# Edge softmax of a graph network with each node's score split into a power of two and a factor in the gathered fp16 row; products of the first stage reordered

**Profiler page.** One profiled execution on the slowest core, in us unless ns is written; L12 is line 12 of the kernel. 1 busy time (PEld: TensorE's weight loads), 2 busy tenths in 40 slices (PEclk: granted clock), 3 DMA queues, 4 the chain that ended last, 5 costly groups with the idle time before them and its releaser, 6 DMA issues. The chain is left out here.

```text
span 3709.3 us, 50808 instructions
## 1 busy us (share of the span) xinstructions
PE 3231.3 (87%) x14540; PEld 2633.0 (71%) x14540; DVE 2369.0 (64%) x5951; ACT 1273.4 (34%) x3021; POOL 2112.9 (57%) x2088
## 2 busy tenths in 40 slices
PE   4888599999999999999996658888888888888888
PEld 2444378888888888888886547677777776767777
DVE  5656555656565656565633467787777877778774
ACT  2453133333333333333332123334343433333332
POOL 1224375656565656565611376777777767676760
PEclk7989799999999999999997579999999998989999
DMA  4334333333333333333312133333333333333330
GB/s 140 95 82 162 108 108 101 111 100 111 100 111 99 112 99 112 100 111 100 112 39 91 46 100 84 90 97 93 96 94 94 97 89 92 91 89 95 91 91 9
DMA packets 221171, 356.30 MB, mean 96 GB/s; under 512 B 48496, under 2 KB 163130, under 8 KB 221111
## 3 DMA queue, kind: packets, MB, share of 16 engines
q0 software_dynamic: 86400, 236.97, 23.1%
q1 hardware_dynamic: 132201, 116.06, 10.6%
q10 hardware_dynamic: 2510, 2.56, 0.2%
HBM read 304.20 MB, written 51.25 MB: 96 GB/s over the span
## 5 line engine op out<-in xcount | busy, mean ns | idle before, releaser
L1609 POOL DMA_INDIRECT ring<-htab,idx x900 | 1011.8, 1124 | 268.1 <-issue 267.8
L397 POOL DMA_INDIRECT ring<-xtab,idx x900 | 944.8, 1050 | 272.8 <-issue 272.1
L1313 ACT ACTIVATE h<-ps,bn 128x250 f32<-128x250 f32 x800 | 401.0, 555 | 931.1 <-PE ps L1118 746.3
L1939 PE MATMUL ps<-ring,kT_all 128*125 128x257 f32 x1800 | 435.9, 404 | 48.0 <-DVE kT_all L2174 48.0
L1939 PEld LDWEIGHTS ps<-ring,kT_all 128*125 128x125 f32 x1800 | 358.8, 201 | 120.3 <-DVE kT_all L2174 58.2
L2088 ACT ACTIVATE h<-ps,cols 128x250 f32<-128x250 f32 x400 | 160.6, 467 | 788.3 <-PE ps L1983 787.7
L2002 PE MATMUL ps<-W,h 128*125 128x256 f32 x1600 | 412.3, 407 | 6.5 <-ACT h L2088 6.5
L1983 PE MATMUL ps<-uT,W 128*128 128x250 f32 x1600 | 403.7, 401 | 0.0
L1118 PE MATMUL ps<-h,W 128*128 128x250 f32 x1600 | 372.6, 375 | 18.6 <-ACT h L1313 18.6
L1246 PE MATMUL ps<-Wo,h 128*125 128x256 f32 x1600 | 380.4, 381 | 3.7 <-ACT h L1313 1.2
L1118 PE MATMUL ps<-uT,W 128*128 128x250 f32 x1600 | 379.1, 379 | 1.8 <-ACT h L1313 1.8
(11 more groups left out here) (324 smaller groups left out, 4182.2 us busy)
## 6 DMA issues: line engine op xcount, KB each, us to landing
ring<-xtab,idx POOLq DMA_INDIRECT x900
ring<-htab,idx POOLq DMA_INDIRECT x900, 2.8
htab<-hrow SPq DMA_DIRECT2D x25, 252.0 KB
xtab<-Wo SPq DMA_DIRECT2D x25, 250.0 KB
nslow_d<-zeros SPq DMA_DIRECT2D x25, 250.0 KB
base<-nslow_d SPq DMA_DIRECT2D x25, 250.0 KB
xin<-in_x SPq DMA_DIRECT2D x25, 250.0 KB
xT<-xnT_d SPq DMA_DIRECT2D x25, 250.0 KB, 3.2
```

The lines of the kernel that those rows point to most:

```text
L397: pool.indirect_dma_start(ring16[:, u, c, 0:2 * D], None, xtab, bass.IndirectOffsetOnAxis(ap=idx[:, u, c:c + 1], axis=0)).then_inc(b_rows[ ...
L1313: act.activation(target[:, m, :], ps[bank][:, m * D:m * D + TP], ACT.Relu, bias=bn[:, layer, 1, 2 * e + m:2 * e + m + 1], scale=bn[:, laye ...
L1609: pool.indirect_dma_start(ring[:, u, c, :], None, htab, bass.IndirectOffsetOnAxis(ap=idx[:, u, c:c + 1], axis=0)).then_inc(c_rows[u], 16)
L1939: last = pe.matmul(ps[u][0:T, 0:D + 1], big[:, u, c, :], ring[:, u, c, 0:D + 1], start=(c == 0), stop=(c == CH - 1))
```

**Timings so far.**

- time, median of 3: 3697.87 us (3693.31 to 3712.1)
- profiled execution: 3711.07 us, span 3709.3 us, mean granted clock 0.922
- PE busy: 3231.3 us (87%)
- PEld busy: 2633.0 us (71%)
- DVE busy: 2369.0 us (64%)
- ACT busy: 1273.4 us (34%)
- POOL busy: 2112.9 us (57%)
- DMA: 356.30 MB, mean 96 GB/s

**Reference program.**

```python
h = h_dir * h_mag                                  # (nodes, 256)
scores = h_src @ a_s + h_tgt @ a_t                 # one per edge
mx = jnp.maximum(segment_max(scores, tgt), -1e9)
ex = jnp.exp(scores - mx[tgt])
se = segment_sum(ex, tgt)
attn_weights = ex / (se[tgt] + 1e-10)
agg = segment_sum(h_src * attn_weights[:, None], tgt)
h_combined = h + agg                               # then mapped into the ball, mixer, experts
```

**Patch.** The second stage also makes, per node, an fp16 row pair. The score is divided into k times ln 2, k a whole number, and a rest; the 256 values and the one are multiplied by exp(rest) times 1024, and stored as two fp16 parts, high and low (2 x 257), followed by k as fp16: 516 fp16 values in `htab16`, as many bytes as the f32 row. The last stage gathers these rows, works on one-hot, maxima and shifts in fp16 with the chunk index innermost, makes all 18 chunks' exponentials in one instruction into fp16 (exp of ln 2 times the whole-numbered difference), and multiplies by the high and the low rows in fp16, so 36 one-pass products a tile instead of 18 f32 ones. The shift is copied to an fp16 tile of edge size first (`widen`). The mask needs no pass of its own, for a missing edge's exponent is far below. In the first stage `dots(k - 1)` comes after both tiles of pair k, with two buffers for keys and values by turns.

```diff
@@ first stage
                 for k in range(PAIRS):
                     keys_values(k, 0)
-                    if k:
-                        dots(k - 1)
                     keys_values(k, 1)
                     for p in turn_at.get(k, ()):
                         turn(p)
+                    if k:
+                        dots(k - 1)
...
-                    wait(act, a_dots, t - 1)
-                    act.copy(kc[:, u, :], ps[2 * u][0:T, :]).then_inc(a_k, 1)
+                    wait(act, a_dots, t - 3)
+                    act.copy(kc[i % 2][:, u, :], ps[2 * u][0:T, :]).then_inc(a_k, 1)
...
                 for k in range(PAIRS):
                     sum_squares(k, 0)
+                    sum_squares(k, 1)
+                    deviations(k)
                     for p in turn_at.get(k, ()):
                         copy_turned(p)
-                    sum_squares(k, 1)
-                    deviations(k)
@@ second stage, VectorE
+                    dve.tensor_scalar(smp[:, 8, :], scores, 1.0 / LN2, ROUND, ALU.mult, ALU.add).then_inc(b_pow, 1)
+                    dve.tensor_scalar(smp[:, 8, :], smp[:, 8, :], ROUND, None, ALU.subtract).then_inc(b_pow, 1)
+                    dve.tensor_copy(h16[:, :, 2 * ROW16], smp[:, 8, :]).then_inc(b_pow, 1)
+                    dve.scalar_tensor_tensor(smp[:, 9, :], smp[:, 8, :], -LN2_HIGH, scores, ALU.mult, ALU.add)\
+                        .then_inc(b_pow, 1)
+                    dve.scalar_tensor_tensor(smp[:, 9, :], smp[:, 8, :], -LN2_LOW, smp[:, 9, :], ALU.mult, ALU.add)\
+                        .then_inc(b_pow, 1)
+                def scaled_rows(p):
+                    wait(dve, b_ve, p + 1)
+                    dve.tensor_scalar(hv[:, :, D], smp[:, 10, :], VALUE_SCALE, None, ALU.mult).then_inc(b_hv, 1)
+                    dve.scalar_tensor_tensor(smp[:, 11, :], smp[:, 10, :], VALUE_SCALE, smp[:, 3, :], ALU.mult, ALU.mult)\
+                        .then_inc(b_hv, 1)
+                    for u in range(2):
+                        dve.tensor_scalar(tmpp[:, u, :], tmpp[:, u, :], smp[:, 11, u:u + 1], None, ALU.mult)\
+                            .then_inc(b_hv, 1)
+                def rows_low(p):
+                    wait(dve, b_hi, p + 1)
+                    dve.tensor_tensor(h16[:, :, ROW16:2 * ROW16], hv, h16[:, :, 0:ROW16], ALU.subtract).then_inc(b_low, 1)
@@ second stage, ScalarE and SyncE
+                def value_exp(p):
+                    act.activation(smp[:, 10, :], smp[:, 9, :], ACT.Exp).then_inc(b_ve, 1)
+                def rows_high(p):
+                    act.copy(h16[:, :, 0:ROW16], hv).then_inc(b_hi, 1)
+                    sp.dma_start(pair_rows(htab16, p), h16[:, :, :]).then_inc(b_h16s, 16)
@@ last stage
-                        ring[:, u, c, :], None, htab,
+                        ring16[:, u, c, 0:2 * ROW1], None, htab16,
...
                 def weighted_sums(i, u):
                     for c in range(CH):
-                        last = pe.matmul(ps[u][0:T, 0:D + 1], big[:, u, c, :], ring[:, u, c, 0:D + 1],
-                                         start=(c == 0), stop=(c == CH - 1))
+                        pe.matmul(ps[u][0:T, 0:ROW16], edge_p[:, u, c, :], ring16[:, u, c, 0:ROW16],
+                                  start=(c == 0), stop=False)
+                        last = pe.matmul(ps[u][0:T, 0:ROW16], edge_p[:, u, c, :], ring16[:, u, c, ROW16:2 * ROW16],
+                                         start=False, stop=(c == CH - 1))
...
+                def widen(i, u):
+                    act.copy(edge_base, col(ps[3][:, P:P + T], CH)).then_inc(c_wide, 1)
                 def edge_exp(i, u):
-                    for c in range(CH):
-                        act.activation(big[:, u, c, :], ps[3][:, P:P + T], ACT.Exp,
-                                       bias=ring[:, u, c, D + 1:D + 2]).then_inc(c_E, 1)
+                    act.activation(edge_p[:, u, :, :].rearrange("p c d -> p d c"), edge[:, u, :, :], ACT.Exp,
+                                   bias=bits[:, 0:1], scale=LN2).then_inc(c_E, 1)
...
-                    dve.tensor_tensor(hot[:, u, :, :], col(relw[:, bass.ds(t * CH, CH)], T),
-                                      mid(iota[:, :], CH), ALU.is_equal).then_inc(c_hot, 1)
+                    dve.tensor_tensor(edge[:, u, :, :], edge_iota, mid(relw[:, bass.ds(t * CH, CH)], T),
+                                      ALU.is_equal).then_inc(c_hot, 1)
...
-                    dve.tensor_tensor(big[:, u, :, :], hot[:, u, :, :], col(hk[:, u, :], T), ALU.mult)\
+                    dve.tensor_tensor(edge[:, u, :, :], edge[:, u, :, :], mid(hk16[:, u, :], T), ALU.mult)\
                         .then_inc(c_V, 1)
-                    dve.tensor_reduce(vm[:, u, :], big[:, u, :, :].rearrange("p c d -> p d c"), AX, ALU.max)\
-                        .then_inc(c_vm, 1)
+                    dve.tensor_reduce(vm[:, u, :], edge[:, u, :, :], AX, ALU.max).then_inc(c_vm, 1)
...
                 def edge_weights(i, u):
-                    dve.scalar_tensor_tensor(big[:, u, :, :], big[:, u, :, :], FAR, hot[:, u, :, :],
-                                             ALU.min, ALU.mult).then_inc(c_P, 1)
+                    dve.tensor_tensor(edge[:, u, :, :], edge[:, u, :, :], edge_base, ALU.subtract).then_inc(c_P, 1)
```

More of the change, by code:

```diff
@@ L48 @@
 FAR = 9.0
+LN2 = 0.6931471805599453
+LN2_HIGH = 0.693359375
+LN2_LOW = -2.12194440e-4
+ROUND = 12582912.0
+SCORE_LIMIT = 600.0
+EDGE_FLOOR = 60.0
+VALUE_SCALE = 1024.0
+EDGE_BITS = 14
+ROW16 = D + 1
 def col(ap, n):
@@ L98, in gps_kernel @@
         htab = nc.dram_tensor("htab", (N, ROW1), F32).ap()
+        htab16 = nc.dram_tensor("htab16", (N, 2 * ROW1), F16).ap()
         hbase_d = nc.dram_tensor("hbase_d", (N, D), F32).ap()
@@ L113, in gps_kernel @@
             .rearrange("p (u c d) -> p u c d", u=2, c=CH)
-        hot = sb("hot", [P, 2, CH, T], F16)
+        hot_flat = sb("hot", [P, 2 * CH * T], F16)
+        hot = hot_flat[:, :].rearrange("p (u c d) -> p u c d", u=2, c=CH)
         big = kT_all[:, 0:2 * CH * T].rearrange("p (u c d) -> p u c d", u=2, c=CH)
         srcw = sb("srcw", [P, NT * CH], I32)
-        relw = sb("relw", [P, NT * CH])
+        relw = sb("relw", [P, NT * CH], F16)
         idx = sb("idx", [P, 2, CH], I32)
@@ L121, in gps_kernel @@
         ones16 = sb("ones16", [P, 1], F16)
-        zeros = sb("zeros", [P, 512])
+        zeros = sb("zeros", [P, 2 * ROW16])
         iota = sb("iota", [P, T])
@@ L131, in gps_kernel @@
         nbound = sb("nbound", [P, 1])
+        nshift = sb("nshift", [P, 1])
+        lowest = sb("lowest", [P, 1])
+        bits = sb("bits", [P, 1])
+        low_all = sb("low_all", [T, NT])
+        hk16 = sb("hk16", [P, 2, CH], F16)
+        h16 = sb("h16", [T, 2, 2 * ROW1], F16)
         Wr = sb("Wr", [P, KD, EX])
@@ L334, in gps_kernel @@
         wide = v_all[:, :, :].rearrange("p t d -> p (t d)")
-        kc = wide[:, 3840:4864].rearrange("p (u d) -> p u d", u=2)
-        vc = wide[:, 4864:5888].rearrange("p (u d) -> p u d", u=2)
+        spare = hot_flat[0:T, 0:4096].bitcast(F32)
+        kc = [wide[:, 3840:4864].rearrange("p (u d) -> p u d", u=2), spare[:, 0:1024].rearrange("p (u d) -> p u d", u=2)]
+        vc = [wide[:, 4864:5888].rearrange("p (u d) -> p u d", u=2), spare[:, 1024:2048].rearrange("p (u d) -> p u d", u=2)]
         vr = [late[0:T, :], acc[:, :, :].rearrange("p u d -> p (u d)")]
@@ L708, in score_bound @@
                     f_step(dve.tensor_scalar(nbound[:, :], hbound[:, :], -1.0, None, ALU.mult))
+                    f_step(dve.tensor_scalar(nshift[:, :], hbound[:, :], 1.0 / LN2, ROUND + EDGE_FLOOR + 4.0, ALU.mult, ALU.add))
+                    f_step(dve.tensor_scalar(nshift[:, :], nshift[:, :], ROUND, None, ALU.subtract))
+                    f_step(dve.tensor_scalar(lowest[:, :], nshift[:, :], -1e9 / LN2, None, ALU.add))
+                    f_step(dve.memset(bits[:, :], EDGE_BITS * LN2))
+                    f_step(dve.memset(h16[:, :, 2 * ROW16 + 1:2 * ROW1], 0.0))
                 def window_flag():
@@ L823, in dots @@
                         for q in range(4):
-                            last = pe.matmul(ps[6][:, q * P:q * P + P], vc[:, u, q * P:q * P + P],
-                                             kc[:, u, q * P:q * P + P], start=False, stop=False,
+                            last = pe.matmul(ps[6][:, q * P:q * P + P], vc[i % 2][:, u, q * P:q * P + P],
+                                             kc[i % 2][:, u, q * P:q * P + P], start=False, stop=False,
                                              skip_group_check=True)
@@ L1047, in gps_kernel @@
         b_hs = sem("b_h_stored")
+        b_pow = sem("b_power_steps")
+        b_ve = sem("b_value_exp")
+        b_hv = sem("b_scaled_rows")
+        b_hi = sem("b_rows_high")
+        b_low = sem("b_rows_low")
+        b_h16s = sem("b_rows_stored")
         b_kc = sem("b_k_v_copied")
@@ L1051, in gps_kernel @@
         xnp = lay[0:T, :].rearrange("p (u d) -> p u d", u=2)
```

(100 more changed lines are left out.)

48 lines of the change are left out of this document (24 added, 24 removed).

**Forecast.** No engine alone was taken to set the last loop, but a circle through several. Gains of 144 us there, 15 in its prologue and 25 in the first stage, less 10 in the middle loop, gave minus 174: 3525 us, range 3445 to 3610.

**After the run.** New time over old: 1.0286, so slower.

| | before | after |
|---|---|---|
| time, median | 3700.76 us (4 runs, 3693.31 to 3712.1) | 3807.53 us (4 runs, 3805.33 to 3809.98) |
| span of the profiled execution | 3709.3 us | 3805.7 us |
| mean granted clock | 0.922 | 0.896 |
| PE, DVE, ACT, POOL busy | 87, 64, 34, 57% | 80, 56, 43, 52% |

The ratio is 1.0286 (95% interval 1.0258 to 1.0314): the change makes the kernel 2.9% slower, where 3525 us had been forecast.

The account below looks back on a forecast made before the run.

Parts of the forecast that it names:

- the circle: Last loop: gather, landing, product, reduction, about eight expert products, weighted sums, gather; 6.6 us shorter, from 62 to 56 us a turn.
- a contiguous reduction instead of a strided one: Last loop, VectorE: the strided reduction of 4.3 us becomes contiguous, an estimated 2.4 us.
- The product ahead of the maxima: Last loop: the product ahead of the reduction becomes 1 us shorter.
- The fp16 passes: Last loop's weighted sums: 36 passes at about 0.14 us instead of 242 ns, 5.0 us a tile instead of 8.7.
- GpSimd's floor of 54 us: Last loop: 36 gathers of 1.12 us plus 0.3 us issue, 27 us a tile with index copy, 54 us a turn.
- later dots with doubled buffers: First stage, where TensorE idles 108 of 400 us: they should recover about 25 us.
- new row work: Middle loop, TensorE 99% busy: row work on ScalarE and VectorE costs 10 us by delayed hand-overs.
- The strongest way to the other side: Handshakes stall the middle loop 4 us a turn, 100 us; GpSimd and clock limit last-loop gain to 50 us: 3750 us.
- the sum: Whole kernel: last loop, its prologue, first stage and middle loop together give minus 174 us.
- the forecast of the last stage: Gains of 144 us in the last loop (6 us times 24 turns) and 15 us in its prologue.

**Why the prediction was wrong.**

The prediction was a gain of 174 us, to 3525 us. The kernel got 107 us slower.

- **The main cause, and the failed step: the exponential was left out.** The prediction drew the last loop as a circle of gather, landing, product, reduction, eight expert products, weighted sums, and said that no engine alone sets it. ScalarE's part of that loop was given no term, though the diff turned the exponential from 18 instructions with 125 elements in a row each (4.70 us a tile) into one that writes 2250 fp16 values with a step of 125 (10.05 us a tile, 4.5 ns an element). ScalarE works its list in order, so the copy of the router's weights and the tanh stood behind it: TensorE waited 12.1 us a turn for the former and 5.5 us for the exponential itself. The turn grew from 61.9 to 68.2 us, the last stage by 145.5 us. With only the step moved from the write to the read, the kernel took 3558.44 us (exponential 4.31 us); with no step in it and a step in TensorE's load instead, 3554.86 us (2.17 us). With that last kernel's exponential repeated to 10.04 us, still without a step, it took 3865.95 us. So the slow write is the cause, and by its hold on ScalarE.
- **Two smaller parts of ScalarE's work had no term either.** The copy of the shift to edge size (`widen`) is new and takes 2.03 us a tile. And the exponential now waits for a subtraction on VectorE: with no step in it, TensorE still stands 4.3 us a turn before the expert biases, against 0.45 us in the kernel before.
- **The shape of a pass was priced for VectorE, not for ScalarE.** The prediction took a contiguous reduction instead of a strided one as worth 1.9 us, and it was: 4.34 to 2.50 us. The same question, asked of the output of the exponential in the same diff, would have given the warning.
- **The sizes on VectorE and TensorE were about right.** The product ahead of the maxima was to be 1 us shorter and went from 2.50 to 1.33 us. The fp16 passes were put at 0.14 us, 5.0 us a tile: they come 0.11 us apart at the higher clock level and 0.215 us at the lower, 6.2 us a tile in the changed kernel, where they follow idle times of 12.1 and 5.5 us, and 5.0 us (171.29 us by 34 tiles) with the write in order. With half of them left out (one execution) the kernel took 3828.75 us: they did not set the turn.
- **The turn that the circle gave is nearly that of the kernel with the write in order, in part by luck.** It was to be 56 us; with the exponential's write in order it is 58.0 us. But the reason "GpSimd's floor of 54 us" was wrong: 36 gathers at 1.00 us with 0.30 us of issue are 47 us a turn there, and GpSimd still waits 9 us a turn for the sums. The wait for the normalized x, 5.1 us, and the weight copy, 6.4 us, are what TensorE stands at, and neither was on the circle.
- **The first stage was underrated.** The later dots with doubled buffers were to recover 25 us; 49 us by the traces, and 47 us with that part alone (3652.56 us). TensorE's wait for the scaled values ahead of the dots, 54.9 us in all before, is 4.2 us after.
- **The middle loop was overrated.** 10 us were put down for its new row work; its length is 1472.0 us as before, with TensorE busy 98% of it. The strongest way to the other side was looked for there, in handshakes of 4 us a turn, and 3750 us named for it. There was none. The danger was in the last loop.

In the terms of the sum: first stage -49 instead of -25, middle loop 0 instead of +10, last stage +145 instead of -159. The last is -103 with the write in order (1839.6 to 3556.8 us): -97 in the loop, where 144 us were forecast, and -7 ahead of it, where 15 us were. So even without the slow write the forecast of the last stage was too good by 56 us.

**What to carry to other kernels.**

When a diff turns the order of a tile's dimensions, follow every instruction that reads or writes it, and price those whose inner step grows, the output most: here the same 2250 fp16 values cost ScalarE 2.17 us without a step, 4.31 us with one on the read, 10.05 us with one on the write. Merging many short instructions into one is worth only what the merged one's pattern leaves, and the small copies that stand behind it on the same in-order engine carry its length to the others. If some engine has to take the step, compare them in the kernel: a step in the stationary load made the sums 3.6 us a tile longer, and the kernel was no slower for it while that gave ScalarE back 2.1 us a tile and part of it filled a wait. Where ScalarE was held for 10 us all the same, the same step made the turn 2.4 us longer (70.6 against 68.2 us).

**What the runs showed of the hardware.**

- ScalarE, 128 x 2250 fp16 exponential: 2170 ns with no step, 4307 ns reading with a step of 18 elements, 10046 ns writing with a step of 125 elements. The steps differ in size, so what of the last is the write and what its larger step is not separated. The Trainium skill ("ScalarE: Activation LUTs", the section "What ACT_TABLE_LOAD costs") gives an activation whose bias is a pointer about 280 ns plus 0.833 ns an element, for every function; by that, as an estimate, 2250 elements are 2154 ns. The run without a step agrees (2170 ns); the rule says nothing of steps, and 4307 and 10046 ns do not follow it.
- The Trainium skill ("SBUF — State Buffer", in the section on the DMA port swizzle) says that SBUF has lines of 16 bytes and that an access that crosses to a new line pays. Steps of 36 and 250 bytes cross one each time, and both were slower here; the page does not say how much, nor that a write may pay more.
- A stationary load of 125 fp16 columns took a median of 138 ns without a step in the kernel with the write in order, and 225 ns in the changed kernel, which ran more of them at the lower clock level. With a step of 18 elements it took 306 to 335 ns, median 331, and the products behind such loads came 0.234 us apart at either level.
- Without a step, fp16 products of 257 columns followed each other by 0.215 us when TensorE came from 12 us of idle time and by 0.11 us at the end of the same sums: the lower level (1.2 GHz) and the higher (2.4 GHz). Less work on TensorE did not pay while it waited: with the low rows' products left out the granted clock of the last loop went from 0.85 to 0.79 and the time up by 21 us, in one execution. Eight f32 passes after 4.75 us of idle time took 3.62 us there, against 1.89 us after 2.62 us in the changed kernel.
